# Scores handed over bank by bank, and the feed-forward weights rounded during the attention rounds

## What was changed

Three things. (1) `unit_ready` and `unit_done` count banks where they counted units of two banks: TensorE announces each bank, ScalarE reads each bank in an instruction of its own (512 columns where there were 1,024), and TensorE waits for each bank. (2) The weights are loaded in the second round and rounded in place by VectorE in 16 pieces of ten instructions, one instruction at the start of each of the steps 7 to 12 from the third round on; what is left of `ffn_weights` turns and copies them, with half of the copies moved from ScalarE to VectorE, and no rounding. (3) Each of the three shift rows is stored once its own part is cut, where all three stores followed the last.

```diff
+WSTEPS = range(7, 13)
...
             def turn_diagonals(m, turned):
-                wait_alone(sp, passed, unit_done, turned)
+                wait_alone(sp, passed, unit_done, 2 * turned)
                 sp.dma_start(skew_rows(dr.skew)[:, :, 0:DREL], rel[:]).then_inc(skew_out, 16)
                 wait_alone(sp, passed, skew_out, (m + 1) * 16)
                 for e in range(2):
                     sp.dma_start(near[:, :, e, :], skew_diagonals(dr.skew, e)).then_inc(skew_in, 16)
-            def store_shift(qb):
-                for r in range(3):
+            def store_shift(m, qb):
+
+                for r, (cut, count) in enumerate(((m_pool, 3 * m + 1), (m_pool, 3 * m + 3), (shift_ready, m + 1))):
+                    wait_alone(sp, passed, cut, count)
                     sp.dma_start(qs[NR + r:NRH:3, qb], shift[:, r, :]).then_inc(shift_in[qb], 16)
             def store_context(g, qb):
...
-                wait_alone(sp, passed, unit_ready, first_of(it) + 1)
+                wait_alone(sp, passed, unit_ready, 2 * first_of(it) + 2)
...
+                if it == 1:
+                    sp.wait_ge(w_set, 4)
+                    fw.load(nc, sp)
                 if not ends:
                     turn_diagonals(it + 1, first_of(it) + rel_place(RUNITS - 1) + 1 + 2)
-                    wait_alone(sp, passed, shift_ready, it + 2)
-                    store_shift(qb1)
+                    store_shift(it + 1, qb1)
...
             def rel_products(m, qb, k, at):
-                pe.wait_ge(unit_done, at + 1)
                 for i in range(4):
+                    if i % 2 == 0:
+                        pe.wait_ge(unit_done, 2 * at + i // 2 + 1)
                     bank = psS[:, 2 * (k % 2) + i // 2, :]
                     ins = t.matmul(bank[:, (i % 2) * DREL:(i % 2 + 1) * DREL], qs[0:NR, qb, k, i * P:(i + 1) * P], c.rel_rows[:],
                                    start=True, stop=True, skip_group_check=True)
-                ins.then_inc(unit_ready, 1)
+                    if i % 2:
+                        ins.then_inc(unit_ready, 1)
...
-                def unit_free(n):
-
-                    pe.wait_ge(unit_done, base + place(n, ends) + 1)
+                def half_free(n, half):
+
+                    pe.wait_ge(unit_done, 2 * (base + place(n, ends)) + half + 1)
                 def near_half(n, half):
                     e, c2 = divmod(n, 2)
-                    if half == 0:
-                        unit_free(n)
+                    half_free(n, half)
                     h = 2 * c2 + half
                     bank = psS[:, 2 * (place(n, ends) % 2) + half, :]
...
-                    if half == 1:
-                        ins.then_inc(unit_ready, 1)
+                    ins.then_inc(unit_ready, 1)
...
                 act.wait_ge(rel_max, m * RUNITS)
-                act.wait_ge(unit_ready, at + 1)
-                a.copy(rel[:, 4 * k:4 * k + 4, :].rearrange("p (b x) r -> p b (x r)", b=2),
-                       psS[:, 2 * (k % 2):2 * (k % 2) + 2, :]).then_inc(unit_done, 1)
+                for half in range(2):
+                    act.wait_ge(unit_ready, 2 * at + half + 1)
+                    x = 4 * k + 2 * half
+                    a.copy(rel[:, x:x + 2, :].rearrange("p x r -> p (x r)"), psS[:, 2 * (k % 2) + half, :]).then_inc(unit_done, 1)
...
-                    act.wait_ge(unit_ready, base + place(n, ends) + 1)
-                    src = psS[:, 2 * (place(n, ends) % 2):2 * (place(n, ends) % 2) + 2, :]
-                    if n < 2 * BAND_STEPS:
-                        e, c2 = divmod(n, 2)
-                        ins = a.activation(band[:, e, 2 * c2:2 * c2 + 2].rearrange("p h u q -> p h (u q)"), src, ACT.Exp)
-                    else:
-                        if n % 2 == 0:
-
-                            act.wait_ge(pv_done, it * VALUE_STEPS + n // 2 - BAND_STEPS + 1)
-                        ins = a.activation(probs[:, n % 4], src, ACT.Exp)
-                    ins.then_inc(unit_done, 1)
+                    for half in range(2):
+                        act.wait_ge(unit_ready, 2 * (base + place(n, ends)) + half + 1)
+                        src = psS[:, 2 * (place(n, ends) % 2) + half, :]
+                        if n < 2 * BAND_STEPS:
+                            e, c2 = divmod(n, 2)
+                            ins = a.activation(band[:, e, 2 * c2 + half].rearrange("p u q -> p (u q)"), src, ACT.Exp)
+                        else:
+                            if n % 2 == 0 and half == 0:
+
+                                act.wait_ge(pv_done, it * VALUE_STEPS + n // 2 - BAND_STEPS + 1)
+                            ins = a.activation(probs[:, n % 4, half], src, ACT.Exp)
+                        ins.then_inc(unit_done, 1)
                     if n % 2 == 1 and RSTEP <= n // 2 < RSTEP + RUNITS and not ends:
                         k = n // 2 - RSTEP
                         copy_rel(it + 1, k, base + rel_place(k))
                 if ends:
                     copy_context(it)
...
+                    if step in WSTEPS and it > 1:
+                        next(weights, None)
...
+            def weight_ops():
+                ch = Chain(dve, w_dve)
+                for i, f in [(i, f) for i in range(2) for f in range(FT)] + [(2, f) for f in range(4)]:
+                    dve.wait_ge(fw.w_in[i], 32 if i < 2 else 16)
+                    if i < 2:
+                        x, width = fw.raw[i][:, f, :], D
+                    else:
+                        x, width = fw.raw[2][:, f // 2, f % 2 * GU:(f % 2 + 1) * GU], GU
+                    nb = width // QBLK
+                    scale, inv, tmp, bits = fw.scale[:, 0, 0:nb], fw.scale[:, 1, 0:nb], fw.tmp[:, 0:width], fw.bits[:, 0:width]
+                    def blk(y):
+                        return y.rearrange("p (b k) -> p b k", k=QBLK)
+                    def wide(y):
+                        return y[:, :, None].broadcast_to([P, nb, QBLK])
+                    if ch.n:
+                        ch.hold()
+                    ch.mark(v.tensor_reduce(scale, blk(x), AX.X, ALU.max, apply_absolute_value=True))
+                    yield
+                    ch.hold()
+                    ch.mark(v.tensor_scalar(scale, scale, 1.0 / 6.0, TINY, ALU.mult, ALU.max))
+                    yield
+                    ch.hold()
+                    ch.mark(v.reciprocal(inv, scale))
+                    yield
+                    ch.hold()
+                    ch.mark(v.tensor_scalar(inv, inv, 1.0 - 2.0 ** -22, None, ALU.mult))
+                    yield
+                    ch.hold()
+                    ch.mark(v.tensor_mul(blk(tmp), blk(x), wide(inv)))
+                    yield
+                    ch.hold()
+                    ch.mark(v.tensor_scalar(bits.bitcast(I32), tmp.bitcast(I32), 0x7F800000, None, ALU.bitwise_and))
+                    yield
+                    ch.hold()
+                    ch.mark(v.tensor_scalar(bits, bits, 1.0, BF, ALU.max, ALU.mult))
+                    yield
+                    ch.hold()
+                    ch.mark(v.tensor_add(tmp, tmp, bits))
+                    yield
+                    ch.hold()
+                    ch.mark(v.tensor_sub(tmp, tmp, bits))
+                    yield
+                    ch.hold()
+                    ch.mark(v.tensor_mul(blk(x), blk(tmp), wide(scale)))
+                    yield
+            weights = weight_ops()
...
+    def load(self, nc, sp):
+        whole = (FT - 1) * P
+        for i in range(2):
+            sp.dma_start(self.raw[i][:, 0:FT - 1, :], self.srcs[i][0:whole, :].rearrange("(f p) d -> p f d", p=P)).then_inc(self.w_in[i], 16)
+            sp.dma_start(self.raw[i][0:FLAST, FT - 1, :], self.srcs[i][whole:FFN, :]).then_inc(self.w_in[i], 16)
+        sp.dma_start(self.raw[2][:], self.srcs[2].rearrange("(k p) f -> p k f", p=P)).then_inc(self.w_in[2], 16)
+        with nc.allow_non_contiguous_dma("small columns, once"):
+            for h in range(HG):
+                sp.dma_start(self.bvc[32 * h:32 * h + HD, :], self.b_v.rearrange("(g h d) -> h d g", g=NG, h=HG)[h]).then_inc(self.ends_in, 16)
+                sp.dma_start(self.rvc[32 * h:32 * h + HD, :], self.rel_v[0:2 * R + 1:2 * R, :].rearrange("r d -> d r")).then_inc(self.ends_in, 16)
...
+            for k in range(KD):
+                dve.wait_ge(w_T, KD + k + 1)
+                v.tensor_copy(wgu[:, k, FFN:FFN + NQ], psW[1][:, k, 0, :]).then_inc(w_copied, 1)
+                v.tensor_copy(wgu[:, k, FFN + NQ:2 * FFN], psW[1][:, k, 1, 0:FFN - NQ]).then_inc(w_copied, 1)
+            dve.wait_ge(o_in, 16 * (HG + 1))
+            dve.wait_ge(o_ready, 1)
+            v.tensor_add(wo[:].rearrange("p (i g) d -> p i (g d)", i=2), wo[:].rearrange("p (i g) d -> p i (g d)", i=2), psW[1][:, 0])
 
...
-                        ins = nc.tensor.transpose(psW[i][:, k, f // 4, (f % 4) * P:(f % 4 + 1) * P], wq[i][:, f, k * P:(k + 1) * P],
```

(132 more changed lines are left out.)

25 lines of the change are left out of this document (1 added, 24 removed).

## The program it belongs to

```python
score = einsum('bhqd,bhkd->bhqk', q, k) + einsum('bhqd,qkd->bhqk', q, rel_k[clip(k - q, -64, 64) + 64])
attn = softmax(score)
ctx = einsum('bhqk,bhkd->bhqd', attn, v) + einsum('bhqk,qkd->bhqd', attn, rel_v[...])
x = x + ctx @ W_out + b_out                     # of layernorm(x)

def fp4_quant_dequant(x):                       # blocks of 16 along the last dim
    scale = maximum(max(abs(xb)) / 6.0, 1e-12)
    return GRID[searchsorted(MID, abs(xb / scale))] * sign(xb) * scale

def fp4_linear(x, w): return quant(x) @ quant(w).T
h = silu(fp4_linear(x, w_gate)) * fp4_linear(x, w_up)     # w_gate, w_up: (704, 256)
x = x + fp4_linear(h, w_down)                              # w_down: (256, 704)
```

## The kernel as it stood

| | |
|---|---|
| median of 3 runs | 2591.05 us (2590.91 to 2592.51) |
| the profiled execution | 2594.04 us, span 2592.3 us |
| TensorE matmul busy | 2382.4 us, 92% |
| VectorE busy | 1930.2 us, 74% |
| ScalarE busy | 1361.9 us, 53% |
| 1060 to 1560 us (rounds) | 500 us: TensorE 479.8, VectorE 372.5, ScalarE 291.1 busy, granted clock 1.00 |
| 2140 to 2180 us (end of attention, weights) | 40 us: TensorE 9.2, VectorE 27.0, ScalarE 3.2 busy, granted clock 0.60 |
| one round (one minus-max in VectorE's timeline to the next, 2029.59 and 2091.25) | 61.66 us |
| one VectorE pass over 128x256 in the token pipeline, as timed there | 0.42 us |

### Its profile

One profiled execution on the slowest core, in us unless ns is written; L12 is line 12 of the kernel. 1 busy time (PEld: TensorE's weight loads), 2 busy tenths in 40 slices (PEclk: granted clock), 3 DMA queues, 4 the chain that ended last, 5 costly groups with the idle time before them and its releaser, 6 DMA issues. The chain is left out here.

```text
span 2592.3 us, 47776 instructions
## 1 busy us (share of the span) xinstructions
PE 2382.4 (92%) x19372; PEld 1179.2 (45%) x19372; DVE 1930.2 (74%) x3509; ACT 1361.9 (53%) x1572; POOL 606.9 (23%) x361
## 2 busy tenths in 40 slices
PE   7879999999999999999999999999999993899997
PEld 3424444444444444444444444444444442566665
DVE  6587777777777777777777777777777726899997
ACT  3405555565555555555555555555555561334442
POOL 5402222222222222222222222222222220011111
PEclk9959999999999999999999999999999996999998
DMA  5723323332333333323332332333222221111110
GB/s 159 184 75 86 85 77 85 88 85 76 85 84 96 93 89 101 99 78 85 85 85 82 93 85 77 85 88 85 76 77 77 71 70 54 43 40 49 49 40 27
DMA packets 275656, 210.35 MB, mean 81 GB/s; under 512 B 17058, under 2 KB 266628, under 8 KB 275332
## 3 DMA queue, kind: packets, MB, share of 16 engines
q1 hardware_dynamic: 274308, 203.37, 28.5%
q0 software_dynamic: 1152, 4.19, 0.6%
HBM read 113.35 MB, written 93.34 MB: 80 GB/s over the span
## 5 line engine op out<-in xcount | busy, mean ns | idle before, releaser
L1047 DVE TENSOR_REDUCE amax<-psA 128x1 f32<-128x512 f32 x2048 | 1327.7, 686 | 494.3 <-PE psA L756 485.9
L1017 ACT ACTIVATE probs<-psS 128x1024 f32<-128x1024 f32 x896 | 885.0, 1023 | 483.5 <-PE psS L867 483.0
L756 PE MATMUL psA<-keys,queries 96*128 96x512 bf16 x2048 | 789.0, 392 | 43.8 <-DVE amax L1047 43.6
L867 PE MATMUL psS<-queries,keys 102*128 102x512 bf16 (+7 forms) x2176 | 632.5, 343 | 44.7 <-ACT rel_scores L996 36.8
L780 PE MATMUL psC<-probs,vals 128*32 128x512 f32 (+7 forms) x4352 | 475.0, 524 | 0.6 <-ACT probs L1017 0.6
L756 PEld LDWEIGHTS psA<-keys,queries 96*128 96x128 bf16 x2048 | 196.4, 97 | 500.5 <-DVE amax L1047 439.2
L717 POOL TENSOR_TENSOR band_probs<-band_probs,side 128x2048 f32<-128x2048 f32 x64 | 288.6, 4533 | 559.5 <-PE psC L880 559.5
L867 PEld LDWEIGHTS psS<-queries,keys 102*128 102x128 bf16 (+1 forms) x2176 | 203.4, 99 | 282.0 <-ACT rel_scores L996 98.1
L1012 ACT ACTIVATE band_probs<-psS 128x1024 f32<-128x1024 f32 x128 | 131.1, 1024 | 224.1 <-PE psS L854 224.1
L996 ACT COPY rel_scores<-psS 128x1024 f32<-128x1024 f32 x128 | 129.3, 1012 | 106.9 <-PE psS L769 106.9
L780 PEld LDWEIGHTS psC<-probs,vals 128*32 128x32 f32 (+1 forms) x4352 | 89.1, 102 | 174.0 <-issue 166.5
(11 more groups left out here) (162 smaller groups left out, 2054.2 us busy)
## 6 DMA issues: line engine op xcount, KB each, us to landing
rel_skew<-rel_scores SPq DMA_DIRECT2D x32, 2048.0 KB, 7.5
rel_near<-rel_skew SPq DMA_DIRECT2D x64, 1024.0 KB, 8.1
keys<-k_ring SPq DMA_DIRECT2D x48, 256.0 KB, 5.7
queries<-q_parts SPq DMA_DIRECT2D x192, 64.0 KB, 2.4
ctx_d<-rden SPq DMA_DIRECT2D x32, 256.0 KB, 2.3
ctx_in<-ctx_d SPq DMA_DIRECT2D x32, 256.0 KB, 2.7
q_parts<-parts SPq DMA_DIRECT2D x16, 384.0 KB, 2.9
k_ring<-parts SPq DMA_DIRECT2D x12, 384.0 KB, 3.1
```

Of the source, the lines that this page charges most:

```text
L756: t.matmul(psA[:, n % 2, :], qs[0:NR, qb, h, u * P:(u + 1) * P], keys[0:NR, par, h, c0:c0 + NQ], start=True, stop=True).then_inc(max_ready, 1)
L867: ins = t.matmul(bank[:, o:o + k], keys[0:nr, par, h, c0:c0 + P], qs[0:nr, qb, h, q0:q0 + k], start=True, stop=True, skip_group_check=True)
L1017: ins = a.activation(probs[:, n % 4], src, ACT.Exp)
L1047: v.reduce_max(amax[:, pair, k:k + 1], psA[:, n % 2, :], AX.X).then_inc(max_taken, 1)
```

## Timing with the edit

New time over old: 0.9741, so faster.

The changed kernel takes 2524.78 us (median of 4 runs, 2524.69 to 2527.13) against 2591.78 us for the kernel before on the same chip: a ratio of 0.9741, with a 95% interval from 0.9724 to 0.9758. The profiled execution's span is 2523.0 us, where it was 2592.3 us.

A forecast was written before the change was run, and what follows sets the result against it. The prediction took TensorE as the limit in the rounds and VectorE's rounding between attention and the token pipeline. It summed 2591 - 31 - 37 + 11 - 3 = 2531 us, range 2502 to 2562 us with 8 chances in 10.

The forecast's parts named there:

- Weights stage: Between attention and the token pipeline, VectorE's rounding is the limit; moving it gives back 31 us of 46.9 us.
- what stays: In the weights stage: three sets of twelve transposes at 2.82 us, copies, W_out products, an add; estimated 16 us.
- Hand-over by banks: In the attention rounds: reading and freeing each bank separately saves 1.2 us in each of 31 rounds, 37 us.
- four waits for the copies of the relative scores: TensorE, mostly in R steps: about four 0.29 us waits a round, each really some 0.45 us, 1.8 us a round.
- the waits for row maxima: TensorE in the rounds: as frequent as the copy waits, they go only in part, as VectorE has its own queue.
- 0.14 us for each unit: ScalarE in the rounds: two 580 ns instructions replace one of 1,023 ns; 36 units, 4.9 us more a round.
- steps with three units: R steps: three units take 3.5 us of ScalarE, about what such a step should take.
- Rounding in the rounds: VectorE's rounding, partly in steps without room (mask steps), costs 0.4 us a round, 11 us.
- the 57 us of VectorE: In the rounds: 160 added rounding instructions of some 0.36 us on average, 2 us of VectorE a round.
- Earlier shift stores: Shift rows stored earlier give perhaps 3 us.
- The sum: Whole kernel: 2591 - 31 - 37 + 11 - 3 = 2531 us.
- The way to the slower side: R steps bound by ScalarE, rounding delays maxima in six steps: rounds grow 1.5 us, about 2607 us; slower: chance 0.05.

## Review

### Why the prediction was right

The prediction was 2531 us, in a range from 2502 to 2562; measured were 2524.8 us. The main cause is in two parts of nearly one size: the hand-over of scores bank by bank, which with ScalarE put back to pairs of banks alone costs 36.0 us (2560.8 us), and the rounding, with the loading of the weights, taken out of the stage between attention and the token pipeline, which fell from 46.9 to 10.7 us.

- **Weights stage, forecast -31 us, measured -36.1 us.** The mechanism was right: the wait for rounded weights had held this stage, and only turns, copies and one product stay. Part of it was not named: VectorE's first rounding instruction came 5.6 us after the start of the stage, once the weights had been loaded, and they are now loaded earlier too. No run separates loading from rounding. The term that was mis-sized is what stays, forecast at 16 us and measured at 10.7 us. I took the turns of before for those of after, three sets of twelve at 2.82 us, 8.5 us together; now 24 turns take 4.55 us and the last twelve 1.53 us, 6.1 us together. The rest is overlap: the copies hold TensorE up for 1.26 us only, and the product starts 1.36 us after the last set of turns. The three sets of before came after waits of 22.38, 9.23 and 6.79 us, and the granted clock was 0.50 (1.2 GHz) in each. Now the first turns start 3.53 us after TensorE's last matmul of attention, still at 0.50; the clock rose while the 24 turns ran without a wait, and the last twelve had 1.00 (2.4 GHz). The page "TensorE: Matmul & The Clock Gate" of the Trainium skill, in "Part 1: The HAM clock gate", says that the array's clock depends on how busy TensorE has been; the two traces agree with that (2.82 us for twelve turns after a wait, 1.53 us for twelve after 24 others).
- **Hand-over by banks, forecast -1.2 us a round and -37 us in all, measured -1.21 us and -36.0 us.** The sum was right, its parts were not: they erred both ways, and that the total came out within 1 us is luck.
  - The prediction took four waits for the copies of the relative scores at 0.45 us each, 1.8 us a round, and held that the waits for row maxima would go as well, in part. They grew instead, from 43.6 to 77.6 us in the whole profile. Freeing the copies bank by bank removes all four waits, yet it shortens a round by 0.78 us only, since it shortens two of the four steps (by 0.39 and 0.37 us). The other two have four maxima and a relative maximum before them, and there TensorE now waits for VectorE instead, 0.58 us in one and 0.79 us in the other in the round looked at. With the relative maximum cut to 32 of 128 columns the waiting step fell from 4.10 to 3.71 us and the kernel to 2500.1 us: VectorE holds these steps.
  - The prediction charged ScalarE 0.14 us for each unit (two banks of scores), because an instruction of 512 columns takes 580 ns and one of 1,024 columns 1,023 ns, and thought that steps with three units would come near to being bound by it. That step of the prediction failed. The three units together take 3.04 us of ScalarE by halves (1182.24 to 1185.28 us) and took 2.95 us whole (1200.51 to 1203.46 us of the kernel before), 0.03 us more for each. Over the whole kernel, ScalarE was busy 1429.5 us by halves and 1361.4 us with pairs put back, 0.06 us for each of 1,152 units. Instructions that follow each other overlap: two copies of 512 columns fill 1.07 us, and the next one starts 0.96 us after the first of them. The page "ScalarE: Activation LUTs" of the Trainium skill, in its section "What ACT_TABLE_LOAD costs", puts the overlap of back-to-back ACTIVATEs at about 93 ns; the trace is near that, with 1.07 - 0.96 = 0.11 us between a copy and the exponential behind it.
  - Not foreseen was a gain of 0.43 us a round from the exponentials: with the copies handed over by bank and the exponentials by pairs the kernel took 2535.7 us, 10.9 us more, because one wait a round for an exponential (31 waits, 9.5 us as shown) stays.
- **Rounding in the rounds, forecast +0.4 us a round and +11 us, measured 11.1 us.** With the 160 instructions left out the kernel took 2513.7 us. The size was right, though the 57 us of VectorE behind it were not: the instructions' own durations add up to 53.6 us, and since they overlap with their neighbours VectorE's busy time is 36.5 us longer with them. They do not cost that much either, since VectorE has room in most steps; they cost where it has none. In the fourth of the steps with copies the wait for maxima is 0.79 us in one round and 0.92 us in another, and 0.58 us without the rounding; and a wait of 0.29 us behind a mask instruction is gone without it.
- **Earlier shift stores, forecast -3 us, measured 6.8 us by the spans and 7.8 us by the medians.** The mechanism was right and the size too small: I read the matmuls' row only. With all three stores behind the last part, the matmuls' waits were 3.1 us longer, but those of the weight loads before them, which contain these, 7.2 us longer.
- **The sum.** In 31 rounds 29.2 us were won, against a forecast of 37 - 11 + 3 = 29 us. Taken one by one, in the same 31 rounds, the hand-over gave 37.4 us, the stores 4.7 us, and the rounding cost 11.6 us: 30.5 us, so they nearly add up. (The whole kernel with pairs put back is 36.0 us slower and not 37.4 us, as its token pipeline took 390.3 us where it took 395.0 us; why is open.) The forecast missed 5.1 us of the weights stage, 1.9 us between the last round's first minus-max instruction and that stage (with all three stores behind the last part again, 2.1 us are lost behind that instruction), and 0.7 us ahead of the rounds and 1.3 us in the token pipeline, which were not in the sum. That makes 69.3 us by the spans, against 60. The medians differ by 67.0 us, since the profiled execution of the kernel before was 2.3 us above its median; hence a time 6 us below the forecast.
- **The way to the slower side**, steps bound by ScalarE and maxima delayed in all six steps with rounding, did not come. ScalarE did not bind, and the rounding cost 0.37 us a round, not 1.5 us.

### What to carry to other kernels

If one engine fills several banks and another empties them, free each bank when it is read rather than the pair, where the trace shows the filling engine waiting for the pair. Before you credit the whole wait, look at the other queue that feeds the same steps: here, in two of four steps, the waits for ScalarE turned into waits for VectorE, and the gain was to be had only in the steps where VectorE had room. Work moved into another stage costs there what it delays, not its busy time: 36.5 us of VectorE cost 11 us. Together with the earlier load it made the stage that it left 36 us shorter.

### What the runs showed of the hardware

- Splitting an instruction of ScalarE of 1,024 columns into two of 512 costs 0.03 us where they follow each other (3.04 against 2.95 us for three units), and 0.06 us on the average of the kernel (1429.5 against 1361.4 us busy, 1,152 units), not the 0.14 us by which two single durations exceed the one.
- A weight load that waits counts too: in 22 rounds only the load before the first matmul with the shift rows was shown waiting, mostly by 0.16 to 0.18 us. Storing the rows earlier shortened the waits of the loads by 7.2 us and those of the matmuls by 3.1 us, and gave back 6.8 us in all.
- VectorE's short instructions overlap with their neighbours: 160 of them, 53.6 us by their own durations, made its busy time 36.5 us longer.
- A wait shown as 0.31 us was worth 0.39 us of a step's length when it went. It had put 0.69 us between the starts of two matmuls of 512 columns, which can follow each other after 0.22 us:

```profile
1135.75 0.38 PE L867 MATMUL psS<-queries,keys 99*128 99x512 bf16 x1
...
1136.44 0.39 PE L867 MATMUL psS<-queries,keys 99*128 99x512 bf16 x1 [0.31 <-ACT rel_scores L996]
```

Of the 0.47 us lost there, about 0.07 us went to the next wait: in the changed kernel the matmul that follows there starts some 0.3 us after the one before it.
